# Order of maximum and replacement in the top-k passes of a cross attention on VectorE

### What does this kernel compute?

```python
def _topk_cross_attn(h, ctx, w_q, b_q, w_kv, b_kv, w_co, b_co):
    B, L, _ = h.shape            # 4, 256
    Lc = ctx.shape[1]            # 512
    q = (h @ w_q + b_q).reshape(B, L, H, D)          # H = 16, D = 8
    kv = (ctx @ w_kv + b_kv).reshape(B, Lc, 2, H, D)
    k, v = (kv[:, :, 0], kv[:, :, 1])
    scores = jnp.einsum('bqhd,bkhd->bhqk', q, k) / jnp.sqrt(jnp.float32(D))
    top_s, top_i = jax.lax.top_k(scores, 16)
    attn = jax.nn.softmax(top_s, axis=-1)
    v_bh = jnp.transpose(v, (0, 2, 1, 3))
    vg = jnp.take_along_axis(v_bh[:, :, None, :, :], top_i[..., None], axis=3)
    o = jnp.einsum('bhqk,bhqkd->bqhd', attn, vg).reshape(B, L, C)
    return o @ w_co + b_co
```

### Which lines change?

In `select` the two loops over the first maxima and over the first replacements become one. Before, VectorE's queue held, for the two score tiles: maximum 0, maximum 1, replacement 0, replacement 1. Now it holds maximum 0, replacement 0, maximum 1, replacement 1. Each replacement waits, as before, for the semaphore that its own tile's maximum raises; that maximum is now the instruction right ahead of it. The second maxima and second replacements keep their order, two and two. Nothing changes on the other engines.

```diff
                 for j in (0, 1):
                     dve.wait_ge(sc_mm, n + j + 1)
                     rows = slice(32 * (r0 + j) + at, 32 * (r0 + j) + at + 8)
                     v.max(top_c[:, jj, rows], bank[j]).then_inc(mx, 1)
-                for j in (0, 1):
-                    rows = slice(32 * (r0 + j) + at, 32 * (r0 + j) + at + 8)
                     dve.wait_ge(mx, n + j + 1)
                     v.match_replace(s1[:, j, :], top_c[:, jj, rows], bank[j], TAKEN).then_inc(mr, 1)
                 for j in (0, 1):
                     dve.wait_ge(mr, n + j + 1)
                     v.max(top2[:, j, :], s1[:, j, :]).then_inc(mx2, 1)
```

### What does the profiler show before the change?

How to read it: one execution, slowest core, us unless ns; L and a number is a source line. 1 busy time by engine, 2 the same in 40 slices (tenths; PEclk the granted TensorE clock), 3 DMA queues, 4 the chain that set the end, 5 groups by cost and what they waited for, 6 DMA issues and landing times.

```text
span 627.9 us, 15415 instructions
## 1 busy us (share of the span) xinstructions
PE 510.5 (81%) x6557; PEld 375.6 (60%) x6557; DVE 466.8 (74%) x1123; ACT 279.7 (45%) x511; POOL 89.0 (14%) x137
## 2 busy tenths in 40 slices
PE   1767888779788888888977888898989888888886
PEld 1553456456456555655655665576667767776774
DVE  2544999989979999979989999987355456455520
ACT  1263334243335453435335355655366555644542
POOL 7013600110000210000120321301111201000000
PEclk9875879976969988968969888989799999999995
DMA  8000000000000000000000000000000000000000
GB/s 246 10 2 0 2 2 2 1 1 3 1 1 2 2 2 1 3 1 1 3 1 1 1 2 3 1 2 2 1 1 2 7 7 6 2 6 6 6 6 4
DMA packets 5022, 5.51 MB, mean 9 GB/s; under 512 B 502, under 2 KB 4124, under 8 KB 4956
## 3 DMA queue, kind: packets, MB, share of 16 engines
q1 hardware_dynamic: 4392, 3.42, 2.0%
q0 software_dynamic: 240, 0.85, 0.4%
q10 hardware_dynamic: 324, 0.27, 0.2%
HBM read 4.02 MB, written 0.52 MB: 7 GB/s over the span
## 4 chain that ended last, share of the span: by engine, by line
DVE 40%; PE 26%; issue 23%; ACT 8%; POOL 2%; DMA 1%; SPq 0%; POOLq 0%; DVEq 0%; ACTq 0%
DVE s L789 10%; DVE top_c L785 9%; DVE top L792 8%; DVE s L795 8%; PE wide L1043 6%; ACT pT L574 2%; PE wide L1085 2%; PE bank L1133 2%; PE wide L1076 2%; PE bank L1120 1%; PE bank L922 1%; DVE early L745 1%; PE wide L1072 1%; DVE early L743 1%; DMA x<-in_x 1%
## 5 line engine op out<-in xcount | busy, mean ns | idle before, releaser
L574 ACT ACTIVATE pT<-wide 128x1024 f32<-128x1024 f32 x128 | 130.9, 1023 | 128.8 <-PE wide L1085 128.8
L802 DVE TENSOR_REDUCE top_l<-wide 128x1 f32<-128x512 f32 x128 | 82.5, 686 | 73.9 <-PE wide L1043 73.7
L1043 PE MATMUL wide<-kc_m,qc_z 32*128 32x512 f32 x256 | 99.4, 751 | 11.6 <-DVE s L789 9.4
L785 DVE MAX8 top_c<-wide 128x8 f32<-128x512 f32 x128 | 82.4, 686 | 24.2 <-PE wide L1043 24.2
L1043 PE MATMUL wide<-early,qc_z 32*128 32x512 f32 x256 | 77.0, 652 | 19.4 <-ACT pT L574 19.3
L1085 PE MATMUL wide<-q_aug,kc_m 32*128 32x128 f32 x1024 | 86.8, 313 | 0.0
L789 DVE MATCH_REPLACE8 s<-top_c,wide 128x512 f32<-128x512 f32 x128 | 86.2, 681 | 0.0
L795 DVE MATCH_REPLACE8 s<-top,s 128x512 bf16<-128x512 f32 x128 | 85.6, 677 | 0.0
L792 DVE MAX8 top<-s 128x8 f32<-128x512 f32 x128 | 81.7, 681 | 0.0
L1085 PE MATMUL wide<-q_aug,early 32*128 32x128 f32 x1024 | 77.2, 291 | 1.8 <-ACT pT L574 1.8
L1085 PEld LDWEIGHTS wide<-q_aug,kc_m 32*128 32x128 f32 x1024 | 72.5, 210 | 0.0
(11 more groups left out here) (190 smaller groups left out, 746.3 us busy)
## 6 DMA issues: line engine op xcount, KB each, us to landing
w_cond<-in_L_xcond_w_ada POOLq DMA_DIRECT2D x1, 576.0 KB, 5.3
w_m<-in_L_xcond_w_m SPq DMA_DIRECT2D x1, 512.0 KB, 5.1
x<-in_x SPq DMA_DIRECT2D x1, 256.0 KB, 5.4
w_m<-in_L_xcond_w_m SPq DMA_DIRECT2D x1, 256.0 KB, 5.2
out<-x SPq DMA_DIRECT2D x4, 64.0 KB, 2.1
x<-in_x SPq DMA_DIRECT2D x1, 192.0 KB, 6.2
w_qkv<-in_L_xcond_w_qkv ACTq DMA_DIRECT2D x1, 192.0 KB, 6.3
out<-x SPq DMA_DIRECT2D x4, 48.0 KB, 1.5
```

Source lines behind the costliest of these rows:

```text
L574: s_.activation(pT[:, (u // 2) % 2, u % 2, :], wide[1][:], ACT.Exp, scale=SCALE).then_inc(expd, 1)
L785: v.max(top_c[:, jj, rows], bank[j]).then_inc(mx, 1)
L802: v.tensor_reduce(top_l[:, jj, at:at + 1], bank[j], AX_X, ALU.max).then_inc(mx, 1)
L1043: mm(bank[j], q[rows], k[rows], start=True, stop=True).then_inc(sc_mm, 1)
```

### What were the times without the change?

| | |
|---|---|
| Time, median of 3 runs | 631.97 us (630.77 to 636.6) |
| Profiled execution, its own time | 629.63 us |
| Its span | 627.9 us |
| PE busy | 510.5 us (81%) |
| PE weight loads busy | 375.6 us (60%) |
| VectorE (DVE) busy | 466.8 us (74%), 1123 instructions |
| ScalarE (ACT) busy | 279.7 us (45%) |
| GpSimd (POOL) busy | 89.0 us (14%) |

### What happened to the run time?

New time over old: 1.0214, so slower.

| | before | after |
|---|---|---|
| Time, median | 631.37 us (628.62 to 636.6, 4 runs) | 645.36 us (644.63 to 646.75, 4 runs) |
| Ratio to before, 95% interval | | 1.0214 (1.0145 to 1.0283) |
| Profiled execution, its span | 627.9 us | 643.8 us |
| VectorE busy | 466.8 us | 479.7 us |
| First maximum of pair 0 to first maximum of pair 63 | 369.1 us | 384.6 us |

The kernel became 14.0 us slower by the medians, and the profiled span 15.9 us longer. Of that span 15.5 us lie between the first maximum of the first top-k pair and that of the last one (384.6 - 369.1).

A forecast was written before the change was run, and what follows sets the result against it. The prediction took VectorE to set the pace in the top-k stretch. From 632 us it added 10 us for dependent gaps and took off 4 us for bank 0's earlier release: 638 us, range 631 to 645.

The forecast's parts named there:

- The gap of 0.11 us, 14 us in all: VectorE's first replacements, each directly behind its maximum: 0.11 us more each, 0.22 us a pair, 14 us over 64 pairs.
- The 70% that would reach the end, 10 us: Of VectorE's added 14 us, about 70% lies on the chain, 10 us; the rest falls where VectorE waits for scores.
- The 4 us given back by the earlier release of bank 0: TensorE's waits for first replacements: bank 0 free some 0.5 us sooner, 13 waits, 6.5 us, of which 4 us counted.
- The later release of bank 1 and of the two maxima: TensorE's inputs: replacement 1 ends 0.2 us later, the augmenting product gets both maxima 0.7 us later, with slack; no cost counted.
- The way to the other side, 625 us: TensorE keeps ahead in crowded stretches: 12 us of VectorE's waiting removed, 5 us paid, 625 us; faster by over 1%: chance 0.12.

### Why the prediction got the direction and the mechanism, and was short by 7 us

**The main cause, shown.** The change made the kernel 14 us slower (645.36 against 631.37 us, ratio 1.0214 with 1.0145 to 1.0283) because each first replacement now stands right behind the maximum whose result it reads. VectorE's passes of 0.68 us otherwise start every 0.60 us, overlapping by 0.08; behind its own maximum, the replacement's value load waits until 0.04 us after the maximum's end. It is 0.27 us for the two gaps of a pair, and 64 pairs make 17 us. With the order kept and only that dependence taken out (the replacements look for constants instead, and the first eight places aren't taken out), the kernel took 632.78 us, ratio 1.0031 (0.9982 to 1.0080), at the same granted TensorE clock in the top-k pairs, 0.86. With the first passes as they were and the second ones alternated instead, it took 650.34 us. Where nothing else holds VectorE up, a pair then took 5.31 us, as with the change, against 5.03 before: the same price at another place.

The Trainium skill, "Perfetto Trace Analysis", section "DVE / Act Engine Instruction", draws the profiled span of a VectorE instruction as ending with the acknowledged write, when the semaphore goes up, and reaching other instructions a little later. The trace agrees: the waiting load begins 0.04 us past the end of the maximum. The Trainium skill, "VectorE: DVE Perf Modes", section "The DRAIN you can't avoid", says of a chain of copies that a semaphore after each costs nothing extra. Read as a rule for the wait on the pass right ahead too, it would have left the time of the change alone. So read it doesn't hold in this kernel: the same order with and without that wait differs by 0.27 us a pair in the traces, and here the measurement decides.

**The gap of 0.11 us, 14 us in all: right in kind, small in size.** The prediction took the price from a reduction and the subtraction behind it in the self attention (0.72 us from start to start, against 0.61 without a dependence). The first replacement has two instructions, and both moved: the load comes 0.73 instead of 0.60 us after the maximum, and itself takes 0.09 instead of 0.07 to 0.08 us. From maximum to replacement it is 0.81 against 0.67 us, 0.14 rather than 0.11. Over 64 pairs that is 17 us and not 14.

**The 70% that would reach the end, 10 us: this step failed.** The prediction let only 70% of the added VectorE time reach the end, read off the share of the selection in the chain of work that ended last (66.7%), as if a longer pass inside the remaining third were free, and put the rest into the 24.2 us for which VectorE waits for scores. Of the 17 us, 15.5 arrived in the length of the top-k stretch. 46 of the 63 intervals between pairs grew by the full price, and the waits did not shrink in exchange: VectorE's idle time ahead of the first maxima was 24.2 us before and 22.8 after. Of both, 9.0 us stand ahead of pair 0, where there is no gap yet to absorb, which the prediction didn't take off. One wait shows how. Ahead of pair 21 VectorE idles for scores, in the kernel before and in the kernel after:

```profile
180.08 1.22 PE L1043 MATMUL wide<-kc_m,qc_z 32*128 32x512 f32 x1
...
182.18 1.30 DVE L785 MAX8 top_c<-wide 128x8 f32<-128x512 f32 x2 [2.08 <-PE wide L1043]
```

```profile
185.68 1.22 PE L1041 MATMUL wide<-kc_m,qc_z 32*128 32x512 f32 x1
...
187.78 0.70 DVE L785 MAX8 top_c<-wide 128x8 f32<-128x512 f32 x1 [2.08 <-PE wide L1041]
```

The scores begin 5.60 us later (185.68 against 180.08), the maximum 5.60 us later, and the wait is 2.08 us in both (0.55 us of the 5.60 arose ahead of pair 0, whose first maximum stands at 56.28 us against 55.73). TensorE's scores had moved by as much as VectorE, so the wait was no buffer for the gaps before it. That TensorE's own bursts begin where VectorE let it go is the likely reason; it is read from such pairs, and no run isolated it. A wait did absorb a gap in places: a wait for ScalarE 5 us earlier fell from 1.17 to 0.90 us.

**The 4 us given back by the earlier release of bank 0: nothing came.** The prediction counted 4 us for scores that could start sooner. TensorE did get bank 0 0.46 us sooner after the start of a pair (1.49 against 1.95 us). With that taken away again (its scores wait for both replacements), the kernel took 645.55 us against 645.36 with it. VectorE has 3.8 us of other passes between the end of the replacement in bank 0 and its next maximum there (214.79 to 218.61 us in one pair), so in most pairs the scores were in time already.

**The later release of bank 1 and of the two maxima: rightly left out.** In the kernel before, with bank 1 handed over 0.6 us later and the augmenting product 1.3 us later, the time was 632.69 us, ratio 1.0010 (0.9972 to 1.0048).

**The way to the other side, 625 us.** The strongest rival needed TensorE to get ahead and half of VectorE's waits to go, 12 us. They fell by 1.4 us of 24.2, and only 15.2 of those lay within the top-k pairs at all.

The sum with the measured terms is 17 us on VectorE, 1.5 us of them absorbed, nothing given back: 15.5 us in the profiled stretch, and 14 us between the medians. The prediction had 638 us (10 - 4 on 632) and 645 as its upper end; the median lies 0.4 us above that end.

One thing stays open. An order in which the tiles alternate but no pass reads the result of the one right ahead of it had the old pace (5.05 us a pair) and took 644.17 us nevertheless, with 38.1 us of waiting for scores in place of 24.2. So it lost nearly as much, in another place. It hands TensorE the second bank and the last marks of a pair later, and the granted TensorE clock over its top-k pairs was 0.83 against 0.87. Which of these it was, or whether one brought the other about, no run shows. A low clock over the top-k pairs as a whole isn't enough for it: with the second passes alternated it was 0.82, and the waits came to 27.1 us.

### What carries over to other kernels?

On an engine that sets the pace, put an independent instruction between one that writes a result and the one that waits for it; two tiles worked side by side (both maxima, then both replacements) do this for free, and here that pairing was worth 14 us of 645. Where the other tile is brought in by another order, look at the whole time and not only at the pace of this engine: one such order had the pace back and lost 12 us elsewhere. Price a dependent neighbour by a row of the same pair of operations, from start to start, and not by durations, which show nothing of it. And don't multiply such a price by the engine's share of the chain: if the engine's partners start from its releases, its waits for them can move along with it, so look whether the idle time ahead of it has another origin before counting it as a cushion.

### What did the runs show of the hardware that had not been expected?

- The load of the eight values ahead of a replacement lasted 0.069 to 0.086 us before (median 0.078) and 0.092 to 0.093 us in all 128 cases after, when it waited for the maximum right ahead. So part of the price of a dependent neighbour stands inside the waiting instruction's own duration.
- The price is the same with scores read from PSUM (first passes, pace 5.31 us) and from SBUF (second passes, 5.31 us), and adds up: with both, the pace is 5.58 us.
